# Moments on two tiles of 64 rows, ten matmuls of zeros ahead of them, and the sums of inner low triples during the coefficients

## The chip, the cores and the metric

The kernel runs on one core of one Trainium2 chip. The metric is device time in microseconds for one execution. Engines are named as in the profile: PE (matmuls), PEld (its weight loads), DVE, ACT, POOL, and SP, which only issues transfers here.

## The reference

512 samples x of 26 fields with 32 numbers each go through two layers of a compressed interaction network, and both layers are summed over the 32 numbers:

```
x1 = einsum('bik,bjk,hij->bhk', x, x, W1) + b1      # 128 maps
x2 = einsum('bik,bjk,hij->bhk', x1, x, W2) + b2     # 128 maps
y  = sum over k of concat(x1, x2)                   # 512 x 256
```

Everything is float32, and x1 itself is not wanted.

## The kernel before

The sums over k are moved ahead of the weights. The kernel makes, for each sample, moments: sums over k of products of two or three fields. The second layer is then a matmul of triple moments with coefficients made from W1 and W2, the first one of pair moments with W1.

**Moments.** Fields are two halves of 13. A *group* is 4 samples (`BL`), whose 4 x 32 values of k stand on the 128 partitions; a *block* is 16 groups, and there are 8 blocks. For a group DVE makes all products of pairs inside a half (`products`, lines 376 to 399; tile `prods`). The matmul of line 493 has a half's products as its weights (105 columns for the high half, 92 for the low one) and moves `x_diag`, in which each sample's fields stand on its own 32 partitions and in its own 27 columns, with zeros elsewhere: 108 columns (`WIDTH`). So one matmul gives the moments of 4 samples. Four groups of one half fill a PSUM bank (`PER_BANK`); a block is 8 banks (`FILLS`), the high and the low half in turn. `fill` (line 489) raises `filled` for each bank; ACT copies the bank to `moments` (`keep`, lines 590 to 599) and raises `kept`. There are 8 banks, so PE waits on `kept` for the bank that it used 8 fills before.

**The order of the work** is written out by hand, one program for each engine.
- PE: 9 matmuls of zeros (`WARM`, lines 486 and 487), blocks 0 and 1, the coefficients (26 times the three matmuls of lines 527 to 529), blocks 2 and 3, 32 transposes of the coefficient sums (line 542, 8 banks, `TURNS`), blocks 4 to 7 (line 546), and the second layer for two chunks of 256 samples (lines 549 to 579).
- ACT: `keep` for blocks 0 and 1, in block 1 in turn with the split of w2 into a high part (line 608); then a copy of each of the 26 coefficients into `d` (line 612); `keep` for blocks 2 and 3; copies of the 8 banks of transposes (line 618); `keep` for blocks 4 to 7; the high parts of the second layer's values (line 637).
- DVE: products of blocks 0 and 1, splits of the weights, products of blocks 2 and 3 (each waits until the block two before is filled), the sums `u_t` and `b2_k` (lines 434 and 435); then it waits until all 26 coefficients are in `d` (line 438) and sums them over the orders of a triple into `s` (`fold`, `fold_rect`, `own`, lines 440 to 462). Among these are the inner low triples, lines 444 to 447, with their `own` sums in lines 457 and 458. Then it raises `sums_ready`, for which the transposes wait (line 536). Then the products of block 4, the low parts of the 8 banks of transposes (line 467, `coef_lo_ready`; a fill of block 4 waits for the low part of the bank that it takes over), and the products of blocks 5 to 7.
- POOL: zeros into `x_diag` (lines 326 and 327), zeros and copies into `s` (lines 332 to 352), inner triples of the high half, and the moves of chunk 0's moments and the cross moves of both chunks.
- SP issues the loads; the diagonals of block t are sent for when block t - 2 is filled (lines 306 to 311). ACT's queue issues the first half of block 0's diagonals, zeros included (`diag_first`, line 583), and those of block 1.

Of the kernel before, what the change touches and what calls it, by code (L numbers as in the profile page):

```python
# [14 lines left out]
MC = M + 1  # L15
BL = 128 // K
GROUPS = BATCH // BL
GB = 16
# [45 lines left out]
WIDTH = BL * MC  # L64
PER_BANK = 4
NB_BANK = PER_BANK * BL
FILLS = 2 * GB // PER_BANK
# [31 lines left out]
WARM = 9  # L99


def build(nc, x_ext, x_cols, diag_first, w_pairs, w1_t, w2_t, b2, eye, out_t):
    with ExitStack() as ctx:
# [48 lines left out]
        x_diag = [sb(f"x_diag{slot}", [128, BL, GB, MC]) for slot in range(2)]  # L152
# [125 lines left out]
        def load_diag(queue, t, g0, g1, loaded):  # L278
            for bl in range(BL):
                rows = slice(K * bl, K * (bl + 1))  # L280
                queue.dma_start(x_diag[t % 2][rows, bl, g0:g1, :].rearrange("p g m -> p (g m)"),
                                x_cols[rows, (t * GB + g0) * MC:(t * GB + g1) * MC]).then_inc(loaded, 16)
# [42 lines left out]
        def _(pool):  # L325
# [11 lines left out]
            nc.gpsimd.memset(s[:, S_INNER + 2:, 100:], 0.0).then_inc(placed, 1)  # L337
            pool.wait_ge(kept, C_FILL + M)
            high = LL + CROSS
            nc.gpsimd.tensor_copy(s[:, S_LOW:S_LOW + NA, LOW_MOVED:LOW_K], d[:, 0:NA, 0:AA]).then_inc(placed, 1)  # L340
            nc.gpsimd.tensor_copy(s[:, NA:HALF, HIGH_MOVED:HIGH_K], d[:, NA:HALF, AA:AB_AT]).then_inc(placed, 1)
# [33 lines left out]
        def _(dve):  # L375
# [61 lines left out]
            low_t, high_t = (S_LOW, S_INNER), (0, HALF)  # L437
            dve.wait_ge(kept, C_FILL + M)
# [4 lines left out]
            fold_rect(AB_AT, low_t, 0, x0, 1, HALF)  # L443
            in_low = d[:, NA:HALF, 0:AA]
            fold(nc.vector, LOW_MOVED, (S_LOW + NA, S_INNER), A_PIECES, 0, low_y, 1, NB, in_low)
            in_high = d[:, 0:NA, AA:AB_AT]
            fold(nc.vector, HIGH_MOVED, (0, NA), B_PIECES, NA, low_y, NB, 1, in_high).then_inc(folded, 1)
# [6 lines left out]
            dve.wait_ge(folded, 1)  # L454
            own(nc.vector, NA, low_t, base[:, :, NA:AA])
            own(nc.vector, AA + NB, low_t, base[:, :, AA + NB:])
            own(nc.vector, LOW_MOVED + NA, (S_LOW + NA, S_INNER), in_low[:, :, NA:])
            own(nc.vector, HIGH_MOVED + NB, (0, NA), in_high[:, :, NB:])
            dve.wait_ge(folded, 2)
# [24 lines left out]
        def _(pe):  # L484
# [4 lines left out]
            def fill(n, slot, q, half):  # L489
                columns = slice(LL, PAIRS) if half else slice(0, LOW_ROWS)  # L490
                rows = HIGH_ROWS if half else LOW_ROWS
                for g in range(PER_BANK):
                    last = nc.tensor.matmul(bank(n)[0:rows, g * WIDTH:(g + 1) * WIDTH],  # L493
                                            prods[slot][:, q * PER_BANK + g, columns],
# [256 lines left out]
```

## Time and profile before

| | us |
|---|---|
| median of the runs (102.82, 103.12) | 102.97 |
| the profiled execution | 102.78 |
| its span, first to last instruction | 101.0 |
| busy: PE, PEld, DVE, ACT, POOL | 95.6, 94.5, 76.4, 71.8, 28.4 |

Times in the rows are from the start of the span. A float32 matmul of the code shows as two MATMUL and two LDWEIGHTS records, one of type fp32r and a transpose as one of each. Records of PE overlap: a group's time is the union of its records, the mean is that of one from start to modelled end. A row of a timeline merges neighbouring instructions of one line, and its shape is that of the first of them.

### The profile page before, as it was taken

What the parts mean: (1) busy time and instruction counts of PE and PEld (TensorE: products, weight loads), DVE (VectorE), ACT (ScalarE), POOL (GpSimd) and SP (SyncE); (2) the same over time, 40 slices, a digit from 0 to 9 for tenths busy, and PEclk for the clock granted to TensorE, in tenths of its full rate; (3) what the DMA queues carried; (4) which work ended last, traced back from release to release, by engine and by line L of the source; (5) the groups of instructions that cost most, each with busy time, mean ns of one, the idle gap of its engine ahead of it and who ended that gap; (6) DMA issues with size and microseconds to landing.
All of it is one profiled execution on the core that took longest, in us unless ns stands there. A gap on an engine that the chain in (4) does not pass through costs nothing.

```text
span 101.0 us, 2231 instructions
## 1 busy us (share of the span) xinstructions
PE 95.6 (95%) x844; PEld 94.5 (94%) x844; DVE 76.4 (76%) x199; ACT 71.8 (71%) x137; POOL 28.4 (28%) x72
## 2 busy tenths in 40 slices
PE   5999999999999999968999999999999999999990
PEld 5999999999999999967999999999999999999980
DVE  0898957899925999999999999401587978997400
ACT  4126799999997677659667767769989679885211
POOL 7200000010005999269992000000069600000000
PEclk9999999999999999999999999999999999999999
DMA  2989995160000005259587742100019787300011
GB/s 62 300 285 383 408 299 130 45 161 3 3 6 0 0 3 118 90 126 180 114 188 160 125 122 61 29 6 0 0 47 150 118 125 161 103 0 0 0 52 52
DMA packets 6170, 10.64 MB, mean 105 GB/s; under 512 B 1652, under 2 KB 4374, under 8 KB 6062
## 3 DMA queue, kind: packets, MB, share of 16 engines
q1 hardware_dynamic: 4384, 8.17, 30.6%
q0 software_dynamic: 1056, 1.67, 9.1%
q10 hardware_dynamic: 720, 0.66, 2.5%
q8 instruction: 6, 0.10, 0.4%
q14 instruction: 4, 0.03, 0.1%
HBM read 6.98 MB, written 0.52 MB: 74 GB/s over the span
## 4 chain that ended last, share of the span: by engine, by line
PE 61%; ACT 18%; DVE 16%; issue 1%
PE ps L493 32%; ACT d L612 11%; PE ps L567 8%; PE ps L568 8%; PE ps L566 8%; DVE s L227 5%; PE ps L487 4%; ACT moments L596 3%; ACT w_hi L608 3%; DVE s L241 3%; PE ps L553 3%; DVE s L235 2%; DVE prods L397 2%; DVE s L225 1%; DVE prods L389 1%
## 5 line engine op out<-in xcount | busy, mean ns | idle before, releaser
L493 PEld LDWEIGHTS ps<-x_diag,prods 128*92 128x92 f32 (+1 forms) x512 | 49.4, 166 | 1.2 <-DVE prods L397 0.9
L493 PE MATMUL ps<-x_diag,prods 128*92 128x108 f32 (+1 forms) x512 | 49.7, 258 | 0.7 <-DVE coef_lo_a L467 0.7
L596 ACT ACTIVATE moments<-ps 105x432 f32<-105x432 f32 x64 | 33.6, 529 | 16.3 <-PE ps L493 16.3
L479 DVE TENSOR_TENSOR value_lo<-moments,value_hi 126x768 fp32r<-126x768 f32 (+3 forms) x20 | 16.2, 848 | 8.3 <-ACT value_hi L637 7.9
L566 PE MATMUL ps<-value_hi,coef_hi 126*128 126x256 f32 (+3 forms) x64 | 18.5, 289 | 0.0
L567 PE MATMUL ps<-value_lo,coef_hi 126*128 126x256 f32 (+3 forms) x64 | 18.1, 283 | 0.0
L637 ACT ACTIVATE value_hi<-moments 126x768 fp32r<-126x768 f32 (+3 forms) x20 | 14.5, 758 | 1.5 <-PE ps L568 1.2
L397 DVE TENSOR_TENSOR prods<-x_ring 128x672 f32<-128x672 f32 (+1 forms) x17 | 13.7, 804 | 0.0
L567 PEld LDWEIGHTS ps<-value_lo,coef_hi 126*128 126x128 f32 (+3 forms) x64 | 12.3, 192 | 0.1
L566 PEld LDWEIGHTS ps<-value_hi,coef_hi 126*128 126x128 f32 (+3 forms) x64 | 12.3, 192 | 0.1
L389 DVE TENSOR_TENSOR prods<-x_ring 128x448 f32<-128x448 f32 (+1 forms) x17 | 10.0, 587 | 2.4 <-DMA x_ring<-x_ext 2.3
L612 ACT ACTIVATE d<-ps 128x352 f32<-128x352 f32 x26 | 11.3, 478 | 0.2
L568 PE MATMUL ps<-value_hi,coef_lo_b 120*128 120x256 f32 (+3 forms) x40 | 11.3, 283 | 0.0
L273 POOL DMA_DIRECT2D second<-moments x18 | 9.1, 516 | 0.0
L527 PE MATMUL ps<-w_hi 128*128 128x352 f32 x26 | 8.5, 328 | 0.0
L528 PE MATMUL ps<-w_lo,w_hi 128*128 128x352 f32 x26 | 8.3, 321 | 0.0
L529 PE MATMUL ps<-w_hi,w_lo 128*128 128x352 f32 x26 | 8.3, 320 | 0.0
L270 POOL DMA_DIRECT2D moments<-moments x4 | 2.3, 592 | 20.4 <-ACT moments L596 20.4
L568 PEld LDWEIGHTS ps<-value_hi,coef_lo_b 120*128 120x128 f32 (+3 forms) x40 | 7.7, 192 | 0.0
L391 DVE TENSOR_TENSOR prods<-x_ring 128x288 f32<-128x288 f32 (+1 forms) x17 | 7.3, 431 | 0.0
L568 PE MATMUL ps<-value_hi,coef_lo_a 126*128 126x256 f32 x24 | 6.8, 283 | 0.0
L422 DVE TENSOR_TENSOR w_lo<-w_raw,w_hi 128x512 fp32r<-128x512 f32 (+1 forms) x7 | 4.6, 654 | 2.1 <-ACT w_hi L608 2.0
(62 smaller groups left out, 107.4 us busy)
## 6 DMA issues: line engine op xcount, KB each, us to landing
x_ring<-x_ext SPq DMA_DIRECT2D x7, 288.0 KB, 4.0
x_diag<-x_cols SPq DMA_DIRECT2D x24, 54.0 KB, 2.1
w_raw<-w_t SPq DMA_DIRECT2D x1, 896.0 KB, 8.3
w_raw<-w_t SPq DMA_DIRECT2D x1, 768.0 KB, 6.6
out_t<-res SPq DMA_DIRECT2D x4, 128.0 KB, 2.1
x_diag<-diag_first ACTq DMA_DIRECT2D x1, 432.0 KB, 4.4
u_raw<-w_t SPq DMA_DIRECT2D x1, 384.0 KB, 8.4
moments<-moments POOLq DMA_DIRECT2D x1, 364.0 KB, 7.3
```

What stands on the lines that cost most here:

```text
L273: queue.dma_start(second[c][HALF * i:HALF * (i + 1), :], alone[:, MC + 4 + i, :]).then_inc(moved_cross[c], 16)
L389: nc.vector.tensor_tensor(pairs(0, LL, [[NA, 4], [1, NA]]), fields(0, [[XH, 2], [0, 4], [1, NA]]), fields(0, [[XH, 2], [1, 4], [1, NA]]), ...
L397: nc.vector.tensor_tensor(pairs(AB_AT, LL + 1, [[NB, NA], [1, NB]]), fields(0, [[XH, 2], [1, NA], [0, NB]]), fields(XB, [[XH, 2], [0, NA], ...
L479: nc.vector.tensor_tensor(value_lo[v % RING][0:rows, 0:n, :], values(c, u0, u1), value_hi[v % RING][0:rows, 0:n, :].bitcast(F32), ALU.subtract
L493: last = nc.tensor.matmul(bank(n)[0:rows, g * WIDTH:(g + 1) * WIDTH], prods[slot][:, q * PER_BANK + g, columns], x_diag[slot][:, :, q * PE ...
L527: nc.tensor.matmul(out, w2_hi[:, j, :], w_hi[:, :], start=True, stop=False)
L566: nc.tensor.matmul(out, coef_hi[0:rows, u, :], hi, start=u == 0, stop=False)
L567: nc.tensor.matmul(out, coef_hi[0:rows, u, :], lo, start=False, stop=False)
L568: last = nc.tensor.matmul(out, coef_lo(u, u + 1)[0:rows, 0, :], hi, start=False, stop=u == SLOTS - 1)
L596: nc.scalar.activation(moments[t // 4][0:rows, MC * half:MC * (half + 1), b0:b0 + NB_BANK], bank(n)[0:rows, 0:PER_BANK * WIDTH].rearrange( ...
L612: nc.scalar.activation(d[:, j, :], bank(C_FILL + j)[:, 0:DW], ACT.Copy).then_inc(kept, 1)
L637: nc.scalar.activation(value_hi[v % RING][0:rows, 0:n, :], values(c, u0, u1), ACT.Copy).then_inc(value_hi_ready, 1)
```

## The change

- **Moments:** a group's matmul becomes two, one for partitions 0 to 63 and one for 64 to 127 (`ROW_TILES`, `TB`), each with the same columns of products as weights and 54 moved columns, into two neighbouring banks. Eight groups now fill a bank, so a step is 8 groups of the high half into two banks and then of the low half into two more; a block still has 8 banks and 8 copies of ACT. Waits for a free bank and for `coef_lo_ready` are those of the second bank of the two. Which sample of the input stands in which place changes on the host, so that results stand where they stood. `x_diag` is half as large, and so are its zeros and `diag_first`.
- **Zeros:** 10 matmuls for 9.
- **Sums of inner low triples:** on DVE `fold` and `own` for them go ahead of the wait for all coefficients, behind a wait for the first 13; on POOL two copies go ahead in the same way.

```diff
@@ -61,10 +61,15 @@
 BANK = 512
 BANKS = 8
-WIDTH = BL * MC
-PER_BANK = 4
-NB_BANK = PER_BANK * BL
-FILLS = 2 * GB // PER_BANK
+
+ROW_TILES = 2
+TB = BL // ROW_TILES
+TILE_ROWS = K * TB
+WIDTH = TB * MC
+PER_BANK = 16 // TB
+NB_BANK = PER_BANK * TB
+STEPS = GB // PER_BANK
+FILLS = 2 * STEPS * ROW_TILES
 C_FILL = 2 * FILLS
...
@@ -96,7 +101,7 @@
-WARM = 9
+WARM = 10
...
@@ -149,7 +154,7 @@
-        x_diag = [sb(f"x_diag{slot}", [128, BL, GB, MC]) for slot in range(2)]
+        x_diag = [sb(f"x_diag{slot}", [128, TB, GB, MC]) for slot in range(2)]
...
@@ -278,7 +283,7 @@
-                queue.dma_start(x_diag[t % 2][rows, bl, g0:g1, :].rearrange("p g m -> p (g m)"),
+                queue.dma_start(x_diag[t % 2][rows, bl % TB, g0:g1, :].rearrange("p g m -> p (g m)"),
...
@@ -335,10 +340,11 @@
             nc.gpsimd.memset(s[:, S_LOW:S_INNER, LOW_K:], 0.0).then_inc(placed, 1)
             nc.gpsimd.memset(s[:, S_INNER + 1, 100 + BC:], 0.0).then_inc(placed, 1)
             nc.gpsimd.memset(s[:, S_INNER + 2:, 100:], 0.0).then_inc(placed, 1)
+            pool.wait_ge(kept, C_FILL + HALF)
+            nc.gpsimd.tensor_copy(s[:, S_LOW:S_LOW + NA, LOW_MOVED:LOW_K], d[:, 0:NA, 0:AA]).then_inc(placed, 1)
+            nc.gpsimd.tensor_copy(s[:, NA:HALF, HIGH_MOVED:HIGH_K], d[:, NA:HALF, AA:AB_AT]).then_inc(placed, 1)
             pool.wait_ge(kept, C_FILL + M)
             high = LL + CROSS
-            nc.gpsimd.tensor_copy(s[:, S_LOW:S_LOW + NA, LOW_MOVED:LOW_K], d[:, 0:NA, 0:AA]).then_inc(placed, 1)
-            nc.gpsimd.tensor_copy(s[:, NA:HALF, HIGH_MOVED:HIGH_K], d[:, NA:HALF, AA:AB_AT]).then_inc(placed, 1)
             nc.gpsimd.tensor_copy(s[:, 0:HALF, CONST:CONST + 1],
                                   d[:, 0:HALF, high + CONST:high + CONST + 1]).then_inc(placed, 1)
             nc.gpsimd.tensor_copy(s[:, S_INNER:, 0:BC],
...
@@ -435,28 +441,32 @@
             nc.vector.tensor_scalar(b2_k[:, :], b2_raw[:, :], float(K), None, ALU.mult).then_inc(b2_ready, 1)
             low_t, high_t = (S_LOW, S_INNER), (0, HALF)
-            dve.wait_ge(kept, C_FILL + M)
-
-            base = d[:, HALF:M, 0:LL]
-            fold(nc.vector, 0, low_t, A_PIECES, 0, x0, 1, HALF, base)
-            fold(nc.vector, AA, low_t, B_PIECES, NA, x0 + NA * HALF, 1, HALF, base[:, :, AA:])
-            fold_rect(AB_AT, low_t, 0, x0, 1, HALF)
+
+            dve.wait_ge(w2_lo_ready, len(W2_PARTS))
+            dve.wait_ge(kept, C_FILL + HALF)
             in_low = d[:, NA:HALF, 0:AA]
             fold(nc.vector, LOW_MOVED, (S_LOW + NA, S_INNER), A_PIECES, 0, low_y, 1, NB, in_low)
             in_high = d[:, 0:NA, AA:AB_AT]
             fold(nc.vector, HIGH_MOVED, (0, NA), B_PIECES, NA, low_y, NB, 1, in_high).then_inc(folded, 1)
+            dve.wait_ge(folded, 1)
+            own(nc.vector, LOW_MOVED + NA, (S_LOW + NA, S_INNER), in_low[:, :, NA:])
+            own(nc.vector, HIGH_MOVED + NB, (0, NA), in_high[:, :, NB:])
+            dve.wait_ge(kept, C_FILL + M)
+
+            base = d[:, HALF:M, 0:LL]
+            fold(nc.vector, 0, low_t, A_PIECES, 0, x0, 1, HALF, base)
+            fold(nc.vector, AA, low_t, B_PIECES, NA, x0 + NA * HALF, 1, HALF, base[:, :, AA:])
+            fold_rect(AB_AT, low_t, 0, x0, 1, HALF).then_inc(folded, 1)
             base2 = d[:, 0:HALF, high_at:high_at + HH]
             fold(nc.vector, 0, high_t, A_PIECES, HALF, x0, HALF, 1, base2)
             fold(nc.vector, AA, high_t, B_PIECES, HALF + NA, x0 + NA, HALF, 1, base2[:, :, AA:])
             fold_rect(CONST + 1, high_t, HALF, x0, HALF, 1).then_inc(folded, 1)
-            dve.wait_ge(folded, 1)
+            dve.wait_ge(folded, 2)
             own(nc.vector, NA, low_t, base[:, :, NA:AA])
             own(nc.vector, AA + NB, low_t, base[:, :, AA + NB:])
-            own(nc.vector, LOW_MOVED + NA, (S_LOW + NA, S_INNER), in_low[:, :, NA:])
-            own(nc.vector, HIGH_MOVED + NB, (0, NA), in_high[:, :, NB:])
-            dve.wait_ge(folded, 2)
+            dve.wait_ge(folded, 3)
             own(nc.vector, NA, high_t, base2[:, :, NA:AA])
             own(nc.vector, AA + NB, high_t, base2[:, :, AA + NB:CONST])
             own(nc.vector, CONST + 1, high_t, base2[:, :, CONST + 1:]).then_inc(sums_ready, 1)
...
@@ -486,33 +496,41 @@
             for i in range(WARM):
                 nc.tensor.matmul(bank(7)[:, 0:128], still[:, :], still[:, :], start=True, stop=True)
-            def fill(n, slot, q, half):
+            def fill(t, n, step, half):
+
                 columns = slice(LL, PAIRS) if half else slice(0, LOW_ROWS)
-                rows = HIGH_ROWS if half else LOW_ROWS
-                for g in range(PER_BANK):
-                    last = nc.tensor.matmul(bank(n)[0:rows, g * WIDTH:(g + 1) * WIDTH],
-                                            prods[slot][:, q * PER_BANK + g, columns],
-                                            x_diag[slot][:, :, q * PER_BANK + g, :], start=True, stop=True)
-                last.then_inc(filled, 1)
+                out_rows = HIGH_ROWS if half else LOW_ROWS
+                for i in range(PER_BANK):
+                    g = step * PER_BANK + i
+                    if half:
+                        for k, (g0, g1) in enumerate(pieces_of(t)):
+                            if g0 == g:
+                                pe.wait_ge(prods_ready, pieces_before(t) + k + 1)
+                    for r in range(ROW_TILES):
+                        rows = slice(TILE_ROWS * r, TILE_ROWS * (r + 1))
+                        last = nc.tensor.matmul(bank(n + r)[0:out_rows, i * WIDTH:(i + 1) * WIDTH],
+                                                prods[t % 2][rows, g, columns], x_diag[t % 2][rows, :, g, :],
+                                                start=True, stop=True)
+                        if i == PER_BANK - 1:
+                            last.then_inc(filled, 1)
             pe.wait_ge(ones_set, 2)
             def moments_of(t):
-                for q in range(FILLS // 2):
-                    for i, (g0, g1) in enumerate(pieces_of(t)):
-                        if g0 == q * PER_BANK:
-                            pe.wait_ge(prods_ready, pieces_before(t) + i + 1)
-                    if t == 0 and q == 0:
+                for step in range(STEPS):
+                    if t == 0 and step == 0:
                         pe.wait_ge(diag_loaded[BLOCKS], 16)
-                    if q == (0 if t else 2):
+                    if step == (0 if t else 1):
                         pe.wait_ge(diag_loaded[t], 16 * BL)
                     for k in range(2):
-                        n = BLOCK_FILL[t] + 2 * q + k
-                        if n >= BANKS:
-                            pe.wait_ge(kept, n - BANKS + 1)
-                        if TURN_FILL <= n - BANKS < TURN_FILL + TURNS:
-                            pe.wait_ge(coef_lo_ready, n - BANKS - TURN_FILL + 1)
-                        fill(n, t % 2, q, 1 - k)
+                        n = BLOCK_FILL[t] + (2 * step + k) * ROW_TILES
+                        end = n + ROW_TILES - 1
+                        if end >= BANKS:
+                            pe.wait_ge(kept, end - BANKS + 1)
+                        for bank_before in range(n - BANKS, end - BANKS + 1):
+                            if TURN_FILL <= bank_before < TURN_FILL + TURNS:
+                                pe.wait_ge(coef_lo_ready, bank_before - TURN_FILL + 1)
+                        fill(t, n, step, 1 - k)
             moments_of(0)
             moments_of(1)
...
@@ -581,7 +599,7 @@
-                          diag_first.rearrange("p (b r) -> p b r", b=BL)).then_inc(diag_loaded[BLOCKS], 16)
+                          diag_first.rearrange("p (b r) -> p b r", b=TB)).then_inc(diag_loaded[BLOCKS], 16)
...
@@ -589,9 +607,9 @@
             def keep(t, f):
                 n = BLOCK_FILL[t] + f
-                half, q = 1 - f % 2, f // 2
+                step, half, r = f // (2 * ROW_TILES), 1 - f // ROW_TILES % 2, f % ROW_TILES
                 rows = HIGH_ROWS if half else LOW_ROWS
-                b0 = (t % 4) * (GB * BL) + q * NB_BANK
+                b0 = (t % 4) * (GB * BL) + (step * ROW_TILES + r) * NB_BANK
                 act.wait_ge(filled, n + 1)
                 nc.scalar.activation(
                     moments[t // 4][0:rows, MC * half:MC * (half + 1), b0:b0 + NB_BANK],
...
@@ -694,11 +712,13 @@
-    x_cols[..., :M] = x.reshape(GROUPS, BL, M, K).transpose(1, 3, 0, 2)
+    grouped = x.reshape(GROUPS // PER_BANK, ROW_TILES, PER_BANK, TB, M, K)
+    x_cols[..., :M] = grouped.transpose(1, 3, 5, 0, 2, 4).reshape(BL, K, GROUPS, M)
-    diag_first = np.zeros((BL, K, BL, 8, MC), np.float32)
+    diag_first = np.zeros((BL, K, TB, 8, MC), np.float32)
-        diag_first[bl, :, bl] = x_cols[bl, :, 0:8]
+        diag_first[bl, :, bl % TB] = x_cols[bl, :, 0:8]
```

## Rows read from the trace of the kernel before

**Rows 1.** The page, chain that ended last, shares of the span by line.
```profile
PE ps L493 32%; ACT d L612 11%; PE ps L567 8%; PE ps L568 8%; PE ps L566 8%; DVE s L227 5%; PE ps L487 4%; ACT moments L596 3%; ACT w_hi L608 3%; DVE s L241 3%; PE ps L553 3%; DVE s L235 2%; DVE prods L397 2%; DVE s L225 1%; DVE prods L389 1%
```

**Rows 2.** PE's timeline: start us, us, engine, line, op, names, shapes, count [idle before].
```profile
1.06 4.21 PE L487 MATMUL ps<-still 128*128 128x128 f32 x18 [1.06 <-DVE still L401]
...
5.33 12.96 PE L493 MATMUL ps<-x_diag,prods 128*105 128x108 f32 x128
...
18.06 0.41 PE L527 MATMUL ps<-w_hi 128*128 128x352 f32 x1
...
30.62 12.29 PE L493 MATMUL ps<-x_diag,prods 128*105 128x108 f32 x128
...
43.81 3.68 PE L542 MATMUL ps<-ident,s 128*128 128x128 f32 x32 [0.91 <-ACT moments L596]
...
48.18 24.50 PE L493 MATMUL ps<-x_diag,prods 128*105 128x108 f32 x256 [0.69 <-DVE coef_lo_a L467]
...
72.53 1.04 PE L553 MATMUL ps<-moments,u_t 118*128 118x256 f32 x4
```

**Rows 3.** DVE's timeline around the sums of triples.
```profile
31.32 0.32 DVE L225 TENSOR_TENSOR s<-d 128x91 f32<-128x91 f32 x1 [2.92 <-ACT d L612]
...
35.01 0.22 DVE L225 TENSOR_TENSOR s<-d 128x42 f32<-128x42 f32 x1
...
36.97 0.33 DVE L225 TENSOR_TENSOR s<-d 128x91 f32<-128x91 f32 x1
...
43.39 0.61 DVE L389 TENSOR_TENSOR prods<-x_ring 128x448 f32<-128x448 f32 x1
...
47.36 1.87 DVE L467 TENSOR_TENSOR coef_lo_a<-ps,coef_hi 128x512 fp32r<-128x512 f32 x3
```

**Rows 4.** Groups by line, weight loads of line 493: busy us, mean ns of one | idle before.
```profile
L493 PEld LDWEIGHTS ps<-x_diag,prods 128*92 128x92 f32 (+1 forms) x512 | 49.4, 166 | 1.2 <-DVE prods L397 0.9 <-issue 0.3
```

**Rows 5.** Groups by line and shape.
```profile
L553 PE MATMUL ps<-moments,u_t 118*128 118x256 f32 x8 | 2.1, 381 | 0.0
...
L566 PEld LDWEIGHTS ps<-value_hi,coef_hi 126*128 126x128 f32 x26 | 5.0, 192 | 0.0
...
L566 PEld LDWEIGHTS ps<-value_hi,coef_hi 100*128 100x128 f32 x8 | 1.5, 190 | 0.0
...
L241 DVE TENSOR_TENSOR s<-s,d 128x126 f32<-128x126 f32 x1 | 0.3, 278 | 0.0
```

**Rows 6.** Timeline of the weight loads, from four short stretches.
```profile
5.30 1.81 PEld L493 LDWEIGHTS ps<-x_diag,prods 128*105 128x105 f32 x12 [0.32 <-issue]
...
43.78 0.42 PEld L542 LDWEIGHTS ps<-ident,s 128*128 128x128 f32 x4 [1.06 <-issue]
...
72.44 0.19 PEld L553 LDWEIGHTS ps<-moments,u_t 118*128 118x128 f32 x1
...
72.44 0.30 PEld L553 LDWEIGHTS ps<-moments,u_t 118*128 118x128 f32 x2
```

**Rows 7.** Windows: two of line 493 alone, two of all engines (PE, PEld, ..., PEclk last but two).
```profile
5.30:6.50 1.20, 1.17 (x6) 1.20 (x7) 1.00 0.84 227
...
52.00:53.20 1.20, 1.20 (x16) 1.20 (x15) 1.00 0.87 197
...
48.00:72.70 24.70, 24.52 (x257) 24.55 (x258) 18.08 (x46) 18.03 (x36) 5.66 (x11) 1.00 0.39 82
...
95.00:101.00 6.00, 3.34 (x24) 3.00 (x22) 0.00 (x0) 0.86 (x2) 0.00 (x0) 1.00 0.13 44
```

**Rows 8.** The page, issues of diagonals: count, KB each, us to landing.
```profile
x_diag<-x_cols SPq DMA_DIRECT2D x24, 54.0 KB, 2.1
...
x_diag<-diag_first ACTq DMA_DIRECT2D x1, 432.0 KB, 4.4
```

**Rows 9.** ACT's timeline: first copy of block 1, and the copies of coefficients.
```profile
13.02 0.53 ACT L596 ACTIVATE moments<-ps 105x432 f32<-105x432 f32 x1 [0.23 <-PE ps L493]
...
19.75 11.53 ACT L612 ACTIVATE d<-ps 128x352 f32<-128x352 f32 x26
```

More of the change, by code:

```diff
@@ L437, in _ @@
             low_t, high_t = (S_LOW, S_INNER), (0, HALF)
+            dve.wait_ge(w2_lo_ready, len(W2_PARTS))
+            dve.wait_ge(kept, C_FILL + HALF)
+            in_low = d[:, NA:HALF, 0:AA]
+            fold(nc.vector, LOW_MOVED, (S_LOW + NA, S_INNER), A_PIECES, 0, low_y, 1, NB, in_low)
+            in_high = d[:, 0:NA, AA:AB_AT]
+            fold(nc.vector, HIGH_MOVED, (0, NA), B_PIECES, NA, low_y, NB, 1, in_high).then_inc(folded, 1)
+            dve.wait_ge(folded, 1)
+            own(nc.vector, LOW_MOVED + NA, (S_LOW + NA, S_INNER), in_low[:, :, NA:])
+            own(nc.vector, HIGH_MOVED + NB, (0, NA), in_high[:, :, NB:])
             dve.wait_ge(kept, C_FILL + M)
@@ L442, in _ @@
             fold(nc.vector, AA, low_t, B_PIECES, NA, x0 + NA * HALF, 1, HALF, base[:, :, AA:])
-            fold_rect(AB_AT, low_t, 0, x0, 1, HALF)
[L444 to L447, printed above, removed]
+            fold_rect(AB_AT, low_t, 0, x0, 1, HALF).then_inc(folded, 1)
             base2 = d[:, 0:HALF, high_at:high_at + HH]
```

## Prediction

> **What bounds the kernel now.** I read the page's chain of waits first, then PE's timeline, then DVE's beside it. The chain [rows 1] gives the moment matmuls of line 493 a third of the span, more than any other line. PE's timeline [rows 2] shows why: PE runs without a gap from the zeros (1.06) through blocks 0 and 1 (5.33 to 18.06), the coefficients (18.06 to 30.62) and blocks 2 and 3, and stops only twice: 0.91 us before the transposes at 43.81 and 0.69 us before block 4 at 48.18. From there blocks 4 to 7 run to 72.53, and the second layer to the end. So the time is: start 5.33, fills 12.73, coefficients 12.56, fills 12.29, a gap, transposes, a gap, fills 24.35, tail 28.47 us (to 101.0). The profiled execution took 102.78 us, 1.78 more than its span; the median of the runs is 102.97, so one sum serves for both. Within 2% of it (100.9 to 105.0) I count as no change; that is about what a measurement of this kernel can tell.
>
> Both gaps are DVE's. It waits for the last kept coefficient until 31.32 and sums triples until 43.39 [rows 3], so the transposes, which need all sums, can't start before that (the row puts PE's 0.91 us down to an ACT copy, but the bank of the first transpose was copied long before). Then it makes block 4's products (43.39 to 47.36) and only then the low coefficient parts, on whose first bank block 4 waits.
>
> **What one moment costs.** A group and half (I call it a unit) is one matmul in the code and two in the trace, each with a weight load of its own: 512 for 256 units [rows 4]. In 12.29 us PE does 64 units, 0.19 us each, or 95 ns for a load with its matmul. Two limits lie close together there. The matmul moves 108 columns. Four of the same kind with 256 columns end 1.04 us after the first starts [rows 2], where one lasts 0.38 [rows 5], so they follow at 0.22, and 108 columns by that need 93 ns. The load: behind the moments one load of 128 columns takes 0.19 us and two together 0.30 [rows 6], so the second began 0.11 after the first. That is 0.85 ns per column, 89 ns for 105 columns and 78 for 92. So matmul and load are nearly level, the matmul a little ahead.
>
> **The change, part by part.** *Two tiles of 64 rows.* Each unit becomes two matmuls of 64 rows and 54 columns, so 1,024 loads and 1,024 matmuls in the trace in place of 512 each. A matmul falls to about 46 ns. A load doesn't fall: loads of 100 and 126 rows with equal columns take 190 and 192 ns [rows 5], so the rows don't count, and its columns stay 105 or 92. The load becomes the limit, and the question is whether the two tiles load beside each other. If so, a unit costs two loads one after another in each tile, 2 x 84 = 168 ns, and a few ns for each hand-over between tiles; if all four are in line, 4 x 84 = 336. The rows give both ends and nothing between, for no matmul here uses less than the whole array. I take 175 ns. The reason: already the load of the next matmul lies under the running one in the same rows (load and matmul are both over 99% busy in blocks 4 to 7 [rows 7]), the rows of the other tile hold other weights and other data, and the program takes the tiles in turn.
>
> The Trainium skill ("TensorE: Matmul & The Clock Gate", section "LDWEIGHTS (loading the stationary operand)") says that a load's time goes by its columns and not by its rows, columns divided by 1.2 in ns. This speaks against the change, as the loads double; the trace agrees that rows don't count [rows 5], and by the page's figure (an estimate) the mean load is 82 ns, and the unit 164 to 171 ns. The same page, in "Part 3: Packing small matmuls — row/col tiling", says that a load overlaps matmuls in flight when it goes to another row group. No row of before shows that. By it a unit is 175 ns; without it, the second rival below.
>
> *Start.* The tenth matmul of zeros costs 4.21 / 9 = 0.47 us [rows 2]. Ahead of the first moment load PE idles 0.32 us [rows 6]; the first diagonal transfer, 432 KB, lands 4.4 us after its issue [rows 8], and half of it is left, so that this idle goes into the tenth. I take +0.2 us (bounds 0 and 0.47): the fills begin at 5.53.
>
> *Blocks 0 and 1.* 64 x 0.175 = 11.2. The first stretch runs slow: in 5.30 to 6.50 PE did 6 matmuls where 16 is usual [rows 7], about half speed, although the granted clock is printed as 1.00. I let that last to 6.6, of which 1.1 us remain, half of it lost: 0.57. The fills end at 5.53 + 11.77 = 17.3 (before 18.06). Cover: ACT. Banks now come in pairs, so its first copy of a block starts two banks after PE has begun, not one. In block 1 it alternates copies and splits of w2, 13.02 to 19.75 [rows 9]; I put that at 13.3 to 20.05. Coefficient j needs bank j copied, and banks go by steps of 0.94 us: j = 7 at 20.3, where PE comes at 17.3 + 7 x 0.48 = 20.7. It holds by 0.4 us; if it doesn't, so much is added.
>
> *Coefficients.* Nothing changes: 12.56, to 29.85.
>
> *Blocks 2 and 3, and the moved folds.* PE needs 11.2 and is free at 41.05. On DVE the inner low triples stood at 35.01 to 36.97, 1.96 us [rows 3], and two own-sums of at most 278 ns each [rows 5], which overlap a little, 0.45 together. They now run in the 2.92 us in which DVE waited for the last coefficient [rows 3]; 2.4 us fit, and the thirteenth coefficient, for which they wait, is kept long before. The rest takes 12.07 - 2.41 = 9.66 from 30.5: sums ready at 40.15. Without that cover the transposes would wait until 42.6. POOL's two copies move likewise, and nothing behind them is waited for until the seventh bank of transposes. So PE ends last, and the transposes begin at 41.1, not 43.81: -2.7.
>
> *Up to block 4.* Transposes take 3.68 [rows 2], to 44.8. DVE makes block 4's products from 40.15 to 44.1 (3.97, as in [rows 3]) and then the low coefficient parts, 0.62 each. PE went on 0.82 us after the products' end when it needed one part; a step now needs two banks, so two parts, 1.44. PE goes on at 45.55, where it was 48.18: -2.63 in all.
>
> *Blocks 4 to 7.* 128 x 0.175 = 22.4 against 24.35: -1.95. Next in line: DVE's first products of block 5 at 44.1 + 8 x 0.62 + 2 = 51.05; PE wants them at 45.55 + 5.6 = 51.15, level. The diagonals of a block are sent for when the one two ahead is filled, land 2.1 us after each issue [rows 8], and have 5.6. ACT's copies, 0.53 per bank [rows 9], fit into 0.7.
>
> *Tail.* 28.47 us stays. Chunk 1's moves start some 1 us later behind the last fill, as two banks come at once; they are wanted far later.
>
> Sum: 101.0 - 2.63 - 1.95 = 96.4, and 1.78 more is 98.2 us. With units of 168 ns (no hand-over) to 187 (9 ns for each of two) the same steps give 96.9 to 100.5.
>
> **Rivals.**
> 1. *The tiles run beside each other but no faster.* PE gets twice the instructions. Four loads of 0.14 us in 0.42 [rows 6] start 0.09 apart, and no row shows a load with its matmul follow much closer; if a pair can't be issued under 47 ns, a unit stays at 0.19. Against: those loads belong to matmuls of 128 columns, so the matmul may set that distance, and a floor of issue is not shown. Then only DVE's earlier sums count: transposes at 42.95, block 4 at 46.65 (-1.5): 101.25 us.
> 2. *All loads in line* (slower). A load waits for the matmul ahead of it to start, and that for its own load, so the tiles never load together. It decides once less than about 87% of one tile's loads lies under the other's, for then a unit is over the present 190 ns (168 + 0.13 x 168). In full it is 336 ns: blocks 0 and 1 end at 27.6, the coefficients at 40.2, blocks 2 and 3 at 61.7; block 4 starts at 65.45, block 7 ends at 108.5; with tail and 1.78 it is 138.7 us. For: where the second load of 128 columns begins 0.11 after the first [rows 6], it hasn't gone ahead of the first one's matmul. Against: with the whole array taken it couldn't.
> 3. *The clock falls.* Matmuls fill only some 46 of 88 ns, so the activity is about half. A half-speed unit is 0.35 us, and the total near 142. Against: in 95 to 101 PE was busy for 3.34 of 6 us, and the granted clock stayed at 1.00 [rows 7].
> 4. *Loads hardly count with 64 rows,* and matmuls bound at about 0.1 us a unit. Then DVE's sums, products and low parts bound from the coefficients on: block 7's products end at 60.4, the fills at 62.1 in place of 72.53: 92.4 us. Against: 100 rows load no faster than 126 [rows 5].
> That the moved folds bring nothing isn't likely: the sums end the last wait ahead of the transposes.
>
> **How the numbers follow.** Forecast 0.57, rival 1 0.14, rival 2 0.14, rival 3 0.04, rival 4 (or a unit between 0.1 and 0.168) 0.11. The predicted time is the forecast's, 98.2 us; its own range is 96.9 to 100.5. The range goes down to rival 4 and up over rival 1, 92.4 to 102.5, which leaves out rivals 2 and 3, 0.18. Faster by over 2% (below 100.9): the forecast, rival 4 and a quarter of rival 1, whose 101.25 lies near the bound, 0.72; within 2%: 0.10; slower: 0.18.
>
> **What would show it.** Right: in blocks 4 to 7 a unit takes about 0.175 us, and units with 105 columns take longer than those with 92 (0.185 and 0.163); the first transpose stands near 41, released by PE and not by DVE; the inner low triples stand on DVE before the last coefficient is kept; block 4 starts near 45.5; the tail is 28.5. Wrong: a unit of 0.19 (rival 1), of 0.33 at a granted clock of 1.00 (rival 2) or at half of it (rival 3); a pause of PE at coefficient 7 for ACT, or at blocks 5 to 7 for DVE's products, would show that a cover was too thin.

## The result, and the profile after

The changed kernel takes 99.69 us in the median of 11 runs (98.95 to 124.97), the one before 102.97 in 10 runs. The ratio is 0.966, with a 95% interval from 0.961 to 0.970; it compares executions in which the granted clock stayed up, because in 6 of the 13 executions of the changed kernel that list a clock it lay below 0.91, and those took 110.0 to 125.0 us. The other seven took 98.75 to 99.69, median 99.26, at clocks from 0.995 to 1.000. So the change brings 3.7 us (102.97 to 99.26) of the 4.8 forecast (102.97 to 98.2), or loses up to 22.

The profiled execution is one of the six: 120.45 us, span 118.3. Up to 47.4 us it ran at full clock. First the page: the chain, the loads of the moments (busy us, mean ns), and the queue of PE's instructions.

```profile
PE ps L511 55%; PE ps L585 7%; PE ps L584 7%; PE ps L586 7%; PE ps L497 4%; PE ps L545 4%; PE ps L571 4%; PE ps L546 4%; PE ps L547 3%; ACT coef_hi L636 3%; ACT moments L614 1%; ACT res L677 0%; DVE still L407 0%
...
L511 PEld LDWEIGHTS ps<-x_diag,prods 64*92 64x92 f32 (+1 forms) x1024 | 64.3, 221 | 2.1 <-issue 2.1
...
q8 instruction: 10, 0.16, 0.6%
```

Line 511 is line 493 of before. Its share of the chain went from a third [rows 1] to 55%, and its 1,024 loads have a mean of 221 ns, though their columns are those of [rows 4]. PE's timeline says where:

```profile
1.06 4.64 PE L497 MATMUL ps<-still 128*128 128x128 f32 x20 [1.06 <-DVE still L407]
5.62 11.75 PE L511 MATMUL ps<-x_diag,prods 64*105 64x54 f32 x256
17.30 0.43 PE L545 MATMUL ps<-w_hi 128*128 128x352 f32 x1
...
29.98 11.35 PE L511 MATMUL ps<-x_diag,prods 64*105 64x54 f32 x256
41.27 3.71 PE L560 MATMUL ps<-ident,s 128*128 128x128 f32 x32
46.41 41.57 PE L511 MATMUL ps<-x_diag,prods 64*105 64x54 f32 x512 [1.43 <-ACT coef_hi L636]
87.91 2.08 PE L571 MATMUL ps<-moments,u_t 118*128 118x256 f32 x4
```

Against [rows 2], blocks 2 and 3 (256 matmuls) fell from 12.29 to 11.35 us, and the transposes follow them without a gap. Blocks 4 to 7 should then take about twice that; they took 41.57. Windows of line 511 alone (us, PE busy, PEld busy, granted clock, DMA):

```profile
30.00:41.00 11.00, 11.00 (x252) 11.00 (x254) 1.00 0.20 50
...
48.00:87.00 39.00, 39.00 (x478) 39.00 (x477) 0.50 0.21 44
```

At 1.00 (2.4 GHz) 252 matmuls of the trace, 63 units of two tiles with two records each, took 11.00 us: 0.175 us a unit. At 0.50 (1.2 GHz) 478 took 39.00: 0.33. The clock fell 1.04 us after block 4 had begun, behind PE's pause of 1.43 us, and came back only in the second layer (91.82), 44.4 us later.

On DVE the moved sums (28.95 to 30.91, lines 230 to 246) now stand ahead of the rest, as the change says:

```profile
25.14 0.38 DVE L401 COPY prods<-x_ring 128x56 f32<-128x56 f32 x1
25.43 0.31 DVE L402 COPY prods<-x_ring 128x48 f32<-128x48 f32 x1
...
28.88 0.14 DVE L441 TENSOR_SCALAR b_k<-b_raw 128x1 f32<-128x1 f32 x1
28.95 0.22 DVE L230 TENSOR_TENSOR s<-d 128x42 f32<-128x42 f32 x1
...
30.51 0.48 DVE L246 TENSOR_TENSOR s<-s,d 128x126 f32<-128x126 f32 x2
30.91 0.33 DVE L230 TENSOR_TENSOR s<-d 128x91 f32<-128x91 f32 x1
...
38.01 2.99 DVE L246 TENSOR_TENSOR s<-s,d 128x273 f32<-128x273 f32 x5
40.92 0.61 DVE L395 TENSOR_TENSOR prods<-x_ring 128x448 f32<-128x448 f32 x1
...
44.88 1.87 DVE L477 TENSOR_TENSOR coef_lo_a<-ps,coef_hi 128x512 fp32r<-128x512 f32 x3
```

The wait of 2.92 us in [rows 3] is gone, the sums are ready at 40.92 in place of 43.39, and the first low part stands at 44.88 in place of 47.36.

Blocks 4 to 7 and the tail at full clock are read from an execution with the same matmuls and diagonals in four slots (`e10_four_slots` below, 99.5 us, span 97.7). Its PE timeline:

```profile
46.73 22.50 PE L514 MATMUL ps<-x_diag,prods 64*105 64x54 f32 x512 [1.34 <-ACT coef_hi L639]
69.16 1.13 PE L574 MATMUL ps<-moments,u_t 118*128 118x256 f32 x4
```

Measured as in the prediction, from the first matmul of block 4 to the first of the second layer, blocks 4 to 7 take 22.43 us (46.73 to 69.16), 128 units of 0.175, and from there to the end of the span are 28.54. (A row's own time ends with its last matmul, so the rows say 22.50 here and 24.50 before.) So the gain is made up of 1.77 us by which block 4 starts earlier (46.41 for 48.18) and 1.92 in blocks 4 to 7 (22.43 for 24.35), less 0.07 in the tail. 46.41 + 22.43 + 28.54 + 1.78 = 99.2 us, which is what the executions at full clock take.

### The profile page after: what moved, and what is told of

Same layout as the page of the kernel before. It is cut to its first block, busy times and chain, and to the rows that moved or that the text cites. A ratio compares the mean times of both kernels' runs of the same rounds, so it can differ in the third digit from the quotient of the medians.

```text
span 118.3 us, 3257 instructions
## 1 busy us (share of the span) xinstructions
PE 113.2 (96%) x1358; PEld 111.4 (94%) x1358; DVE 76.6 (65%) x199; ACT 68.3 (58%) x137; POOL 28.3 (24%) x72
## 4 chain that ended last, share of the span: by engine, by line
PE 93%; ACT 4%; issue 0%; DVE 0%
PE ps L511 55%; PE ps L585 7%; PE ps L584 7%; PE ps L586 7%; PE ps L497 4%; PE ps L545 4%; PE ps L571 4%; PE ps L546 4%; PE ps L547 3%; ACT coef_hi L636 3%; ACT moments L614 1%; ACT res L677 0%; DVE still L407 0%
## 5 line engine op out<-in xcount | busy, mean ns | idle before, releaser
L511 PEld LDWEIGHTS ps<-x_diag,prods 64*92 64x92 f32 (+1 forms) x1024 | 64.3, 221 | 2.1 <-issue 2.1
L511 PE MATMUL ps<-x_diag,prods 64*92 64x54 f32 (+1 forms) x1024 | 64.7, 304 | 1.4 <-ACT coef_hi L636 1.4
L614 ACT ACTIVATE moments<-ps 105x432 f32<-105x432 f32 (+1 forms) x64 | 31.1, 526 | 36.8 <-PE ps L511 36.8
L630 ACT ACTIVATE d<-ps 128x352 f32<-128x352 f32 x26 | 10.4, 505 | 0.1
```

Of the source, the lines that this page charges most:

```text
L511: last = nc.tensor.matmul(bank(n + r)[0:out_rows, i * WIDTH:(i + 1) * WIDTH], prods[t % 2][rows, g, columns], x_diag[t % 2][rows, :, g, :] ...
L614: nc.scalar.activation(moments[t // 4][0:rows, MC * half:MC * (half + 1), b0:b0 + NB_BANK], bank(n)[0:rows, 0:PER_BANK * WIDTH].rearrange( ...
L630: nc.scalar.activation(d[:, j, :], bank(C_FILL + j)[:, 0:DW], ACT.Copy).then_inc(kept, 1)
```

## Experiments

The medians of the kernel before, run beside these kernels, lay between 102.4 and 102.8. Lines are those of each kernel's own profile.

**The change again, and its two parts.** `e1_change_again` is the changed kernel once more, with no edit. `e2_tiles_alone` takes the changed kernel and puts the inner low triples back to where they were, on DVE and on POOL. `e3_folds_alone` takes the kernel before and moves them:

```diff
             low_t, high_t = (S_LOW, S_INNER), (0, HALF)
-            dve.wait_ge(kept, C_FILL + M)
...
+            dve.wait_ge(w2_lo_ready, len(W2_PARTS))
+            dve.wait_ge(kept, C_FILL + HALF)
             in_low = d[:, NA:HALF, 0:AA]
...
+            dve.wait_ge(kept, C_FILL + M)
```

> The changed kernel once more, for a profile and for how often its clock falls. Theory: two matmuls of 64 rows load side by side, so a unit (one group, one half, both tiles) takes 0.174 us in every stage at the full clock, and executions without a fall take 98.9 to 99.7 us. In some executions the granted clock goes to half inside blocks 4 to 7; those take 110 to 125 us. Rival: the fall is a disturbance from outside; then the kernel before, run beside it on the same chip, shows it as often.

Measured: 99.98 and 100.32 us at a clock of 1.000 (ratio of these 0.975 [0.967, 0.983]); 105.08, 111.07, 114.12 and 120.31 at 0.81 to 0.89. The first two are a little over what was expected, and 105.08 lies below. The profiled one (120.31) shows the fall of the first profile again: 0.50 from 47.75 to 92.12. The rival is out: of the 50 executions of the kernel before that were run beside all these kernels, 46 have a clock of 0.995 to 1.000 and four of 0.980 to 0.982, and those four took 105.4 to 107.8 us. So the kernel before loses the clock too, but seldom and for little.

> The two tiles and ten zeros, but the inner low triples summed behind all coefficients as before. Theory (the sums end the wait ahead of block 4): DVE's list behind the last coefficient (30.5 us) is 12.07 us again, products 3.97, low parts and waits 1.5, so block 4 starts near 48.1 instead of 46.4, and the time is 99.3 + 1.7 = 101.0 us. Rival (the moved sums are hidden anyway): 99.3 us. Units 0.174 us in both.

Measured: 100.94, 100.43, 101.08 and 100.95 us, ratio 0.981 [0.974, 0.988]. As expected. PE's timeline:

```profile
42.89 5.35 PE L555 MATMUL ps<-ident,s 128*128 128x128 f32 x32 [1.63 <-DVE s L246]
48.17 22.50 PE L506 MATMUL ps<-x_diag,prods 64*105 64x54 f32 x512
```

The fills are as fast as with the whole change, but PE waits 1.63 us for DVE's sums and block 4 starts at 48.17, as before. So tiles alone are worth the 1.9 us of blocks 4 to 7 (22.44 from block 4 to the second layer, at 70.61), and the moved sums turn the earlier end of blocks 2 and 3 into an earlier block 4. The clock fell here too, at 43.87 among the transposes, but was back at 47.28, before block 4.

> The kernel before with the inner low triples summed during the coefficients, whole array, nine zeros. Theory: they fit into the 2.92 us in which DVE waited; sums ready near 41.0, transposes follow block 3 at 43.0 and block 4 starts at 46.7 for 48.18; 1.5 us less than before, 101.4 us. Rival (gain of the change is all from the tiles): 102.9 us.

Measured: 102.23 to 106.66 us in 12 runs, ratio 1.000 [0.996, 1.004]: a miss, no gain at all. The profiled execution is the longest of them. POOL's timeline, then PE's:

```profile
36.92 8.07 POOL L227 TENSOR_TENSOR s<-d 128x5 f32<-128x5 f32 x5
45.08 0.95 POOL L241 TENSOR_TENSOR s<-s,d 128x126 f32<-128x126 f32 x3
```

```profile
42.29 2.78 PE L547 MATMUL ps<-ident,s 128*128 128x128 f32 x24
46.08 1.09 PE L547 MATMUL ps<-ident,s 128*128 128x128 f32 x8 [1.01 <-POOL s L241]
47.01 12.29 PE L498 MATMUL ps<-x_diag,prods 128*105 128x108 f32 x128
61.68 13.48 PE L498 MATMUL ps<-x_diag,prods 128*105 128x108 f32 x123 [2.39 <-issue]
```

Five small sums of POOL took 8.07 us, one of them 6.5, and that one ended (44.7) as DVE's products of block 4 did (44.6); in the kernel before the five took 1.12. The transposes waited 1.01 for them. Block 4 still started 1.17 us earlier than before, but then PE stood for 2.39 us at the first fill of block 6 and ran at half clock from 62.62 to 66.04. The page gives "issue" for this stop; this fill waits for block 6's diagonals, which were issued from 53.26 to 56.88, and the slowest transfer of diagonals in this run took 5.7 us to land. So they are the likely reason; that isn't shown. Whether the executions of 102 to 103 us lost their gain in this way isn't shown, as none of them was profiled.

**What makes a unit take 0.175 us.** `e4_tile_by_tile` gives the same matmuls in another order: a bank is filled by one tile, then the next by the other.

```diff
-                for i in range(PER_BANK):
-                    g = step * PER_BANK + i
...
-                    for r in range(ROW_TILES):
+                for r in range(ROW_TILES):
+                    for i in range(PER_BANK):
+                        g = step * PER_BANK + i
```

> The same matmuls in another order: for each pair of banks all eight groups of tile 0, then all eight of tile 1. Theory (loads run side by side only where the matmul just ahead in the queue belongs to the other tile): four loads in line, unit 0.34 us, fills 256 x 0.344 = 88 us for 44.5, total near 143 us, clock at 1.00 or lower. Rival (the array is twice as fast with 64 rows by itself, the order is of no account): 99 us.

Measured: 178.36 us. Blocks 0 and 1 in PE's timeline, then windows of line 511:

```profile
5.51 30.47 PE L511 MATMUL ps<-x_diag,prods 64*105 64x54 f32 x256
...
51.00:56.00 5.00, 5.00 (x76) 5.00 (x76) 1.00 0.00 0
90.00:140.00 50.00, 50.00 (x396) 50.00 (x394) 0.50 0.09 20
```

At full clock 76 loads in 5.00 us are 66 ns each, about 0.27 us a unit in place of 0.175. Expected was 0.344, the loads of one tile wholly in line. In the trace some 0.27 us of each bank, its first loads and matmuls, lie beside the bank ahead of it, and that is the difference. So the gain hangs on the turn-taking; and this order also loses the clock, at 8.74 already and again at 56.53 and 87.25, each time with PE busy throughout.

`e6_low_128_columns` loads 128 columns for the low half in place of 92; the extra rows of the bank aren't copied.

```diff
-                columns = slice(LL, PAIRS) if half else slice(0, LOW_ROWS)
-                out_rows = HIGH_ROWS if half else LOW_ROWS
+                columns = slice(LL, PAIRS) if half else slice(0, 128)
+                out_rows = HIGH_ROWS if half else 128
```

> The changed kernel with 128 columns of products as weights in the low half instead of 92 (the further ones are not copied out of the bank). Theory (loads are the limit, one after another in each tile): a low unit goes from 0.164 to 2 x (0.109 + 0.006) = 0.23 us at the full clock, a high one stays at 0.184; total at the full clock 99.3 + 128 x 0.066 = 107.7 us. Rival (matmuls or the issue of instructions are the limit): low units stay at 0.164 and the total at 99.3 us.

Measured: 123.54 us. PE's timeline:

```profile
31.41 13.27 PE L511 MATMUL ps<-x_diag,prods 64*105 64x54 f32 x256
...
48.26 10.75 PE L511 MATMUL ps<-x_diag,prods 64*105 64x54 f32 x208
60.93 30.03 PE L511 MATMUL ps<-x_diag,prods 64*105 64x54 f32 x304 [1.92 <-issue]
```

Blocks 2 and 3 take 13.27 us in place of 11.35, at full clock: 1.92 / 32 = 0.060 us more for each low unit, so 0.163 + 0.060 = 0.22, near the 0.23 expected, for 36 columns more in each of two loads in a chain. With matmuls of the same 54 columns and the same number of instructions, the loads are the limit. (Each matmul also writes 128 rows of its bank in place of 92, which this run doesn't separate; in `e4` the rows stay and only the order changes.) The total is long for another reason: PE stood 1.92 us in the middle of block 5 (59.01 to 60.93), and in that stop the clock fell (59.99 to 94.13).

`e11_four_tiles` sets `ROW_TILES = 4`: four tiles of 32 rows and 27 moved columns, with two waits put where the larger step needs them.

> The changed kernel with four tiles of 32 rows: 27 moved columns, 16 groups and four banks to a step, products of a block only when the one two ahead is filled in full. Theory (in each tile two loads one after another, and 6 ns for each further tile to take its turn): a load with its matmul follows at 84 + 18 = 102 ns, a unit takes 0.20 us at the full clock, 26 ns more than with two tiles; 99.3 + 6.7 = 106 us if the clock stays, which with a quarter of the array's work in flight it may not. Rival (turns cost nothing): 0.17 us a unit.

Measured: 138.34 us. Blocks 0 and 1 took 21.96 us, where two tiles took 11.75, and the clock fell twice later on: at 44.78 in block 2, with no stop of PE before it, and at 72.09. The first stretch of block 4 ran at full clock. PE's timeline for blocks 0 to 3, then a window of line 513:

```profile
5.62 21.96 PE L513 MATMUL ps<-x_diag,prods 32*105 32x27 f32 x512
...
41.82 18.69 PE L513 MATMUL ps<-x_diag,prods 32*105 32x27 f32 x512
...
66.50:69.30 2.80, 2.80 (x124) 2.80 (x128) 1.00 0.81 109
```

The high half's 128 loads here are 16 units (four tiles, two loads each). From the start of the first of them (66.41) to the first of the low half (69.37) are 2.95 us: 0.185 us a unit, which is what two tiles take for this half. Expected was 0.20 in the mean of both halves; the rival, that turns between tiles cost nothing, is right. But four chains of two loads are as long as two: smaller tiles bring nothing either.

**What makes the clock fall.** Theory at first: PE's pause of 1.4 us ahead of block 4. `e5_zeros_between` fills it with one small matmul of zeros between each two banks of transposes, into the next bank:

```diff
                 last.then_inc(filled, 1)
+                if m < TURNS - 1:
+                    pe.wait_ge(kept, TURN_FILL + m + 1 - BANKS + 1)
+                    nc.tensor.matmul(bank(TURN_FILL + m + 1)[:, 0:128], still[:, :], still[:, :], start=True,
+                                     stop=True)
```

> The changed kernel with one matmul of zeros (whole array, into the bank that comes next) behind each of the first seven banks of transposes, 7 x 0.21 = 1.5 us, which is PE's pause ahead of block 4 (1.4 us). Theory (the clock falls because of that pause): block 4 starts at 46.4 to 46.7 as before, the granted clock stays at 1.00, and every execution takes 99 to 100.5 us. Rival (half-filled matmuls of the tiles let the clock fall by themselves): still about half of the executions take 105 to 125 us.

Measured: 100.0, 117.34, 119.38, 113.78, 115.62 and 109.88 us. The theory fell. The profiled execution is that of 100.0 us, at full clock throughout; its PE timeline:

```profile
46.41 11.35 PE L511 MATMUL ps<-x_diag,prods 64*105 64x54 f32 x256
58.37 11.35 PE L511 MATMUL ps<-x_diag,prods 64*105 64x54 f32 x256 [0.61 <-DMA x_diag<-x_cols]
```

The pause is gone and block 4 starts no later, but there is another one, of 0.61 us, for the diagonals of block 6.

`e7_pause_whole_array` and `e8_pause_two_tiles` add the same wait, for all eight low parts, ahead of block 4: the first to the kernel before, the second to the changed one.

```diff
+            pe.wait_ge(coef_lo_ready, TURNS)
             for t in (4, 5, 6, 7):
```

> The kernel before (whole array) with one wait more: PE begins block 4 only when all eight low parts are made, some 4 us after the transposes end. Theory (a pause lets the clock fall, and matmuls on the whole array bring it back soon): granted clock 0.50 for some 3.4 us, then 1.00 for the rest of blocks 4 to 7; 102.8 + 4.1 + 1.7 = 108.6 us. Rival (a fall lasts until the second layer whatever the fills are): 0.50 in all of blocks 4 to 7, some 131 us.

> The changed kernel with the same wait. Theory (matmuls of 64 rows and 54 columns don't bring the clock back): granted clock 0.50 from the pause to the second layer, units of 0.333 us, block 4 from 50.0, 123.5 us, and so in every execution. Rival (the clock comes back as with the whole array): 99.3 + 3.5 + 1.7 = 104.5 us.

Measured: 108.44 and 123.51 us, both as expected. Windows of the moments' line in the first, then PE's timeline and a window of the second:

```profile
51.90:55.90 4.00, 4.00 (x22) 4.00 (x23) 0.50 0.77 168
56.00:78.00 22.00, 22.00 (x234) 22.00 (x234) 1.00 0.15 36
```

```profile
49.46 42.49 PE L511 MATMUL ps<-x_diag,prods 64*105 64x54 f32 x512 [4.83 <-DVE coef_lo_b L477]
```

```profile
49.50:91.80 42.30, 42.30 (x512) 42.28 (x512) 0.50 0.15 34
```

Both pauses (4.87 and 4.83 us) bring the clock down. Fills of the whole array had it back 4.2 us after they began (55.98); fills of two tiles, PE busy all the time, didn't get it back in 42.30 us.

Next theory: the late diagonals. `e10_four_slots` gives them four slots, so that SP can send for them four blocks ahead; `e9_four_slots_and_zeros` has the zeros of `e5` as well.

```diff
-        x_diag = [sb(f"x_diag{slot}", [128, TB, GB, MC]) for slot in range(2)]
+        x_diag = [sb(f"x_diag{slot}", [128, TB, GB, MC]) for slot in range(4)]
...
-                sp.wait_ge(filled, BLOCK_FILL[t - 2] + FILLS)
+                sp.wait_ge(filled, BLOCK_FILL[max(t - 4, 0)] + FILLS)
```

> The changed kernel with the zeros between transposes of the run before, and with four slots for the diagonals instead of two (they are half as large now), so that a block's diagonals are sent for when the block four ahead is filled, and block 6's land before POOL's moves begin. Theory (the clock falls where PE pauses, ahead of block 4 or, where diagonals are late, ahead of block 6): no pause of PE over 0.3 us from block 4 to the second layer, granted clock 1.00, every execution 98.5 to 100 us. Rival (tiles let it fall without a pause): about half of the executions take 105 to 125 us.

> The changed kernel with four slots for the diagonals alone, so that only the pause of 1.4 us ahead of block 4 is left. Theory of pauses: executions take either 98.5 to 100 us or, with a fall at 47 to 48 us, 117 to 121, and none lies between 104 and 116. Rival: times anywhere up to 125 us, in about half of the executions.

Measured: 117.02, 99.08, 99.18, 113.96, 115.92 and 99.49 us for the first, 99.5, 115.58, 112.24, 100.74, 99.06 and 100.28 for the second. Both miss: falls are as frequent as ever. But now the profile of the first caught one. PE's timeline, and the DMA queues in 52 to 55 and in 55 to 58 us:

```profile
46.94 8.74 PE L514 MATMUL ps<-x_diag,prods 64*105 64x54 f32 x194
58.08 26.64 PE L514 MATMUL ps<-x_diag,prods 64*105 64x54 f32 x318 [2.39 <-issue]
```

```profile
q0 software_dynamic: 226, 0.35, 60.1%
...
q8 instruction: 1, 0.02, 2.4%
```

PE stops in the middle of block 5, where it waits for no engine and no buffer, and starts again 2.39 us later at half clock. In the same stretch one 16 KB packet of PE's instructions runs (55.29 to 56.43), behind three microseconds in which POOL's moves of chunk 0 took 60% of the DMA engines. `e6` stopped behind the same record of PE, the 1,729th, at other work: there 208 matmuls of blocks 4 and 5 were done, here 194, because 14 records of zeros stand ahead. So the place goes by the count of instructions (loads are counted with the matmuls). Short stops of PE in `e10` to `e12` lie behind the 449th, five times 256 earlier.

The other profiles show the same packet, and how far PE has come when it starts. In `e2` 1,442 of PE's records have begun, in `e10` and `e5` 1,541 and 1,542, and PE doesn't stop at the 1,729th; in `e6` and `e9`, where it does, 1,670 and 1,696.

So the last theory: PE's instructions come in 16 KB pieces, 10 in place of 6, and during the tiled fills a new piece is due every 5 to 6 us. One of them is due while chunk 0's moves run; when it is late, PE stops, and tiled fills don't win the clock back. `e12_late_moves` takes `e9` and holds those moves back until block 6 is filled:

```diff
+            pool.wait_ge(filled, BLOCK_FILL[6] + FILLS)
             pool.wait_ge(kept, TURN_FILL)
```

> The kernel with four slots and zeros once more, with chunk 0's moves by POOL held back until block 6 is filled, so that from block 4 to block 6 no move stands in the transfer engines when PE's instructions are loaded (each load 256 instructions of PE, 5.6 us of tiled fills). Theory (the pauses of PE with releaser issue, of 1.9 to 2.6 us, are late loads of instructions behind the moves, and the clock falls there): no such pause before the end of block 7 and a granted clock of 1.00 until then in all six executions; the second layer then waits some 10 us for the late moves, 109 to 111 us in each, with no spread. Rival (tiled fills let the clock fall by themselves, or the load of instructions is late for another reason): as before, about half of the executions some 12 to 18 us over the others.

Measured: 112.07, 112.51, 112.21, 112.41, 111.77 and 111.93 us, up to 1.5 us over the expectation. PE's timeline:

```profile
46.43 22.50 PE L515 MATMUL ps<-x_diag,prods 64*105 64x54 f32 x512
79.99 2.04 PE L579 MATMUL ps<-moments,u_t 118*128 118x256 f32 x4 [11.05 <-DMA second<-moments]
```

And the window of line 515:

```profile
46.50:68.80 22.30, 22.30 (x512) 22.30 (x512) 1.00 0.24 50
```

All 512 matmuls in 22.50 us at full clock, and no spread: the six agree within 0.8 us, where `e9` spreads over 18. What they have in common is the price, an 11.05 us wait for the held moves (and the half clock that begins in it, 70.02 to 83.68). So fills with two tiles in turn kept the clock where nothing stopped PE ("issue" took 0.3 us of it in all), and without the moves the long stops are gone. The packet of instructions starts at record 1,460 here. That it is the instructions that the moves delay, and not only the diagonals, rests on `e9`, whose diagonals had four slots, and on these counts; no run delays the instructions alone.

No version here reaches the 99 us of the changed kernel in every execution; `e2`, with 100.4 to 101.1 in all four, comes nearest. Moves that leave room for the instructions without the 11 us weren't tried.

## Why the prediction was right, and where it missed

*The unit* (0.175 us, with 0.185 and 0.163 for 105 and 92 columns). Right, and for the reason given. By the starts of the first loads of neighbouring pairs of banks it is 1.480 / 8 = 0.185 and 1.307 / 8 = 0.163; `e6` shows that columns of weights set it, `e4` that the loads have to lie beside each other. The two tiles' loads start 6 to 7 ns apart. Rivals 1, 2 and 4 are out: 0.175 is neither 0.19 nor 0.336 nor 0.1. The Trainium skill ("TensorE: Matmul & The Clock Gate", "Part 3: Packing small matmuls — row/col tiling") has a load go ahead beside matmuls of another row group; here the trace agrees, with those 6 to 7 ns.

*Start, blocks 0 and 1, coefficients.* 5.62 for 5.53, 17.30 for 17.3; the coefficients run to 29.9. ACT's thin cover at the first coefficients held.

*The moved sums: "2.4 us fit".* This step failed in part. The 2.92 us were the wait of before, but in the same sum the coefficients ended 0.77 us earlier, and that comes off the wait; DVE also came to it 0.55 later (28.95 for 28.40). From 28.95 to about 30.6 only 1.65 us were left, and the moved sums, 1.96 long, pushed the rest to 30.91 in place of 30.5. As they were 1.96 and not 2.41, more was left for the rest: 10.01 in place of 9.66. Sums ready at 40.92, 0.77 late.

*Transposes from 41.1, released by PE.* Right: 41.27, without a gap.

*Block 4 from 45.55.* It was 46.41: 0.77 from the sums, by way of the products and the low parts, and 0.09 on the two low parts (1.53 us from the products' end for 1.44). This is most of the 1.06 us between 98.2 and the 99.26 measured at full clock; 0.03 is from blocks 4 to 7 (22.43 for 22.4) and 0.07 from the tail.

*Tail 28.47.* Right: 28.54 at full clock.

*"The clock falls", 0.04.* This is what was sized wrong. It fell in 6 of 13 executions. The row cited against it, 95 to 101 us of [rows 7], is of the second layer, whose matmuls take 126 rows; it says nothing of tiles of 64. The price, about 142 us, was for a fall from the start; a fall within block 4 gave 120. And with two tiles in turn, half-filled matmuls alone, the rival's reason, weren't enough: the profiled executions of `e10` and `e12` ran all fills at 1.00, and in every profile in which the clock fell within these fills, a stop of PE of 1.40 us or more begins ahead of the fall. (In `e4` and `e11`, with another order or smaller tiles, it fell without one.) What the prediction lacked are the stops of PE: the one ahead of block 4, which stood in its own sum (44.8 to 45.55; it was 44.98 to 46.41) with nothing said of what it does to the clock, and the doubling of PE's instructions in its other sense, which it weighed as a limit of issue (rival 1), not as 10 packets of instructions in place of 6 beside POOL's moves.

Open stays why a stop of 1.34 us ahead of block 4 left the clock up in `e10` and one of 1.43 brought it down in the profile after, and why none of the four executions of `e2` fell in blocks 4 to 7. There block 4 starts 1.8 us later against the same moves, and the packet of instructions came in time (at record 1,442, where `e12` without moves has 1,460); that this is the reason is only argued, as one execution was profiled.

## What to carry to other kernels

Where weight loads bound small matmuls, splitting the rows in two tiles pays only as much as the loads of two tiles are shorter than what one tile's matmuls and loads took together (here 0.175 for 0.19 us), and only if the program takes the tiles in turn. A unit of work that is moved into a wait has to fit into the wait as it is after the change, with all that the change moves ahead of it. Here half-filled matmuls didn't win back the clock that a stop had cost: look for every place where PE can stand, the loading of its own instructions among them, before the number of instructions is doubled.

## What the runs showed of the hardware

- The granted clock came back 3.4 us after it had fallen (`e3`) and 4.2 us after the fills had begun (`e7`) when matmuls used 128 rows, and not within 42.30 us (`e8`) with two tiles of 64, with PE busy throughout in `e7` and `e8`. The two kinds of matmuls differ in moved columns too (108 and 54), and no run separates rows from columns.
- PE's instructions come by DMA in pieces of 16 KB, 10 of them here, and where one came late PE paused with the releaser "issue": 1.92 us in `e6`, 2.39 in `e9`. That the one causes the other is argued above from the place of the stop, not shown by a run that delays the instructions alone.
- POOL and DVE each took longer at times beside the other. While POOL's two moved copies ran (24.81 to 25.69), two of DVE's copies took 0.38 and 0.31 us, where the same ones take 0.18 elsewhere; this is 0.33 of the 0.55 us by which DVE came late to its wait. In `e3` a POOL sum of a few elements took 6.5 us beside DVE's last sums and its products. The Trainium skill ("Advanced Engine Details and Errata", section "GPSIMD Details") has POOL share a read and a write interface with DVE, with conflicts where a DVE instruction runs in a 2-port mode or has two inputs in SBUF; the products have two, and the trace of `e3` agrees in that. But DVE's sums before them have two inputs as well, and beside those most of POOL's sums took 0.2 to 0.4 us.
